# Attention and quantised feed-forward: one stack per side, fp32 projections, another order of the stages

**Profile.** One profiled execution on the slowest core, in us unless ns is written; L12 is line 12 of the kernel. 1 busy time (PEld: TensorE's weight loads), 2 busy tenths in 40 slices (PEclk: granted clock), 3 DMA queues, 4 the chain that ended last, 5 costly groups with the idle time before them and its releaser, 6 DMA issues.

```text
span 231.9 us, 5240 instructions
## 1 busy us (share of the span) xinstructions
PE 195.9 (84%) x1663; PEld 138.3 (60%) x1667; DVE 170.6 (74%) x409; ACT 132.2 (57%) x283; POOL 116.7 (50%) x125
## 2 busy tenths in 40 slices
PE   7763985799589996999799959998999779888881
PEld 2531763667347774787577837865778556546540
DVE  5881778367938685798799966988999598654583
ACT  2621331487419862886499627864986568686111
POOL 7758259125632486448654855386548612340530
PEclk9998599799959997999999988999999999999998
DMA  6999996969992969596689495977987585100111
GB/s 176 337 269 130 133 132 105 143 93 126 123 137 42 130 105 153 69 131 106 153 138 115 98 180 76 133 112 164 130 108 116 130 131 67 45 1 3 45 45 45
DMA packets 29954, 27.11 MB, mean 117 GB/s; under 512 B 3568, under 2 KB 29936, under 8 KB 29936
## 3 DMA queue, kind: packets, MB, share of 16 engines
q1 hardware_dynamic: 29936, 26.89, 72.6%
HBM read 5.77 MB, written 2.10 MB: 34 GB/s over the span
## 4 chain that ended last, share of the span: by engine, by line
PE 36%; DVE 18%; DMA 17%; SPq 12%; issue 8%; ACT 5%; POOL 3%; DVEq 0%; ACTq 0%; POOLq 0%
DMA ksm<-kp 14%; SPq L333 8%; PE ps_m L908 8%; PE ps_s L880 6%; PE ps_m L840 6%; PE ps_t L896 6%; DVE negmax L669 5%; PE ps_m L830 4%; PE ps_m L926 3%; SPq L346 2%; SPq L347 2%; DMA bk_s<-in_bk 2%; PE ps_m L868 2%; DVE z L701 1%; POOL qp L423 1%
## 5 line engine op out<-in xcount | busy, mean ns | idle before, releaser
L669 DVE TENSOR_REDUCE negmax<-ps_s 128x2 f32<-128x512 f32 x128 | 85.2, 684 | 35.6 <-PE ps_s L880 35.0
L592 ACT ACTIVATE probs<-ps_t 128x512 f32<-128x512 f32 x128 | 74.2, 592 | 44.7 <-PE ps_t L896 44.4
L880 PE MATMUL ps_s<-ksm,qsm 112*128 112x256 bf16 x256 | 51.7, 288 | 17.9 <-DMA ksm<-kp 14.0
L896 PE MATMUL ps_t<-qst,kst 98*128 98x256 bf16 x256 | 50.9, 282 | 3.0 <-DMA qst<-shift_lo 2.4
L880 PEld LDWEIGHTS ps_s<-ksm,qsm 112*128 112x128 bf16 x256 | 25.0, 102 | 26.1 <-issue 13.8
L908 PE MATMUL ps_m<-probs,vx 128*32 128x256 f32 x512 | 35.5, 396 | 1.2 <-ACT probs L592 1.1
L896 PEld LDWEIGHTS ps_t<-qst,kst 98*128 98x128 bf16 x256 | 19.9, 100 | 21.5 <-issue 11.8
L418 POOL TENSOR_TENSOR rstd<-ve,half_neg 128x2 f32<-128x2 f32 x16 | 11.1, 696 | 35.3 <-DVE ve L609 35.3
L439 POOL TENSOR_TENSOR ctx_t<-ctx_s,ctx_cut 128x512 fp32r<-128x512 f32 x8 | 10.2, 1277 | 26.2 <-DVE ctx_cut L624 26.2
L445 POOL TENSOR_TENSOR onT_t<-onT,onT_cut 128x512 fp32r<-128x512 f32 x7 | 9.4, 1338 | 27.3 <-DVE onT_cut L624 27.3
L908 PEld LDWEIGHTS ps_m<-probs,vx 128*32 128x32 f32 x512 | 13.8, 110 | 14.0 <-issue 8.3
(11 more groups left out here) (105 smaller groups left out, 360.4 us busy)
## 6 DMA issues: line engine op xcount, KB each, us to landing
qst<-qp SPq DMA_DIRECT2D x48, 128.0 KB, 5.1
kst<-kp SPq DMA_DIRECT2D x48, 128.0 KB, 4.9
qsm<-qp SPq DMA_DIRECT2D x24, 128.0 KB, 4.3
ksm<-kp SPq DMA_DIRECT2D x24, 128.0 KB, 4.1
ctx_s<-in_ctxT SPq DMA_DIRECT2D x8, 256.0 KB, 4.0
out<-x_s SPq DMA_DIRECT2D x7, 256.0 KB, 2.2
x_s<-in_x SPq DMA_DIRECT2D x1, 1536.0 KB, 7.9
x_s<-in_x SPq DMA_DIRECT2D x2, 256.0 KB, 3.3
```

What stands on the lines that cost most here:

```text
L592: nc.scalar.activation(probs[:, s % RING, :], ps_t[s % 2][:].rearrange("p k q -> p (k q)"), ACT.Exp, scale=SCALE).then_inc(exp_done, 1)
L669: nc.vector.tensor_reduce(negmax[:, h // TURN, s, h % TURN:h % TURN + 2], scored[:], axis=AX.X, op=ALU.max, negate=True).then_inc(s_read, 1)
L880: last = nc.tensor.matmul(ps_s[filled_bank][:, j, :], qsm[b.par][0:SMALL_ROWS, h, s * P:(s + 1) * P], ksm[b.par][0:SMALL_ROWS, h, :], star ...
L896: last = nc.tensor.matmul(ps_t[h % 2][:, k, :], kst[b.par][0:STACK, h, k * P:(k + 1) * P], qst[b.par][0:STACK, h, :], start=True, stop=True)
```

**Starting point.**

| what | value |
| --- | --- |
| median of 3 runs | 233.84 us (232.49 to 235.65) |
| span of the profiled execution | 231.9 us |
| TensorE matmul busy | 195.9 us (84%) |
| VectorE busy | 170.6 us (74%) |
| ScalarE busy | 132.2 us (57%) |
| GpSimd busy | 116.7 us (50%) |
| DMA queue of the kernel | 26.89 MB, 72.6% of 16 engines |
| row maxima (L669), 128 instructions | 85.2 us busy, 684 ns each |
| exponentials (L592), 128 instructions | 74.2 us busy, 592 ns each |
| filler products with zeros (L812) | 57 into `ps_t`, 6 into `ps_m` |

**Reference program.**

```python
def xattn(query, key, value, ...):
    q = split_heads(query @ Wq + bq)
    k = split_heads(key @ Wk + bk)
    v = split_heads(value @ Wv + bv)
    attn = softmax(einsum('bhqd,bhkd->bhqk', q, k) * SCALE)
    x = einsum('bhqk,bhkd->bhqd', attn, v)
    return x.transpose(0, 2, 1, 3).reshape(B, Nq, C) @ Wo + bo

def ffn(x, ternary_weight, bias, act_scale):
    scale = maximum(act_scale, 1e-05)
    x_dq = clip(round(x / scale), -127, 127) * scale
    return einsum('bsi,oi->bso', x_dq, ternary_weight - 1.0) + bias

x = x + xattn(layernorm(x), ctx_1024, ctx_1024, ...)
x = x + ffn(layernorm(x), ...)                           # all in fp32
```

**Modification.**

- The small stacks are gone. Both score passes read `qst` and `kst`: the first pass their 96 rows of six terms, the second all 98 rows. These stacks and `vx` are three deep.
- A term's rows lie six partitions apart (`t:CORE:TERMS`) instead of side by side.
- K, V and the output are projected in plain fp32. The cuts, heads and tails of the context, of the weights and of the attention output are gone.
- The schedule starts one iteration earlier (-3), with the normalisation of batch i+3. K is projected at the start of an iteration, both halves of V are projected in the same iteration as K and Q of their batch, and the stack of `prep` is written in the iteration that projects it. Inputs are loaded batch by batch. The loop is unrolled, and the order of all stages stands in tables.
- A table entry of `PE_AT` holds the step, the batch offset and the shared bank.
- The maxima of 8 heads and both token halves are turned in one transpose to 16 x 128, where there were two to 8 x 256.
- The list of filler products is empty; the nine at the start stay.

```diff
-SMALL = 3
-ZERO_ROWS = P // 2
-SMALL_ROWS = ZERO_ROWS + SMALL * HD
+LIVE = 3
...
-FIRST, LAST = -2, BATCHES + 1
-LOOP = (2, 6)
+FIRST, LAST = -3, BATCHES + 1
...
+PE_AT = {      
+    "k": (0, 2, 1),
+    "pv3": (2, -1, 2),
+    "max1": (1, 0, 0),
+    "xnT": (3, 2, 1),
+    "norm0": (4, -1, 2),
+    "norm1": (5, -1, 1),
+    "q": (5, 2, 0),
+    "pv0": (7, 0, 2),
+    "onT": (8, -1, 0),
+    "v": (6, 2, 1),
+    "xqT": (9, -2, 2),
+    "max0": (10, 1, 0),
+    "pv1": (10, 0, 1),
+    "y": (12, -1, 0),
+    "bias": (12, 0, 2),
+    "ffn": (12, -2, 2),
+    "pv2": (15, 0, 2),
+}
+SECOND = {"k": 0, "q": 5, "v": 8, "y": 14}
...
+POOL_AT = {
+    "stats2": 0, "k_mid": 1, "k_lo": 2, "q_mid": 3, "q_lo": 4, "ones": 8, "stats1": 6, "x2b": 5, "xbo": 7,
+}
+SP_AT = {
+    "shift1": 1, "k": 2, "q": 3, "late": 5, "shift0": 4, "x": 0, "ctx": 6, "out": 7,
+}
+IDLE = {}
...
-        qst, kst = two("qst", [P, HEADS, SEQ], BF16), two("kst", [P, HEADS, SEQ], BF16)
-        qsm, ksm = two("qsm", [P, HEADS, SEQ], BF16), two("ksm", [P, HEADS, SEQ], BF16)
+        qst, kst = several(LIVE, "qst", [P, HEADS, SEQ], BF16), several(LIVE, "kst", [P, HEADS, SEQ], BF16)
...
-                    sp.dma_start(dst[b.par][block_rows(t), :, :], parts[name][b.par][order[t]][:]).then_inc(stacks_in[b.par], 16)
+            def stack(name, dst, order, b):
+                wait(sp, t_done, HEADS * (b - LIVE + 1))
+                for made, part in ((hi_made, 0), (mid_made, 1), (lo_made, 2)):
+                    sp.wait_ge(made[name], b + 1)
+                    for t in [t for t in range(TERMS) if order[t] == part]:
+                        sp.dma_start(dst[b % LIVE][t:CORE:TERMS, :, :],
+                                     parts[name][b % 2][part][:]).then_inc(stacks_in[name][b % LIVE], 16)
...
-                    last = nc.tensor.matmul(ps_s[filled_bank][:, j, :], qsm[b.par][0:SMALL_ROWS, h, s * P:(s + 1) * P],
-                                            ksm[b.par][0:SMALL_ROWS, h, :], start=True, stop=True)
+                    last = nc.tensor.matmul(ps_s[n % S_BANKS][:, j, :], qst[b % LIVE][0:CORE, h, s * P:(s + 1) * P],
+                                            kst[b % LIVE][0:CORE, h, :], start=True, stop=True)
...
-                for s in range(ST):
-                    last = nc.tensor.transpose(ps[f"max{g}"][0:TURN, s * P:(s + 1) * P], negmax[:, g, s, :], ident[:])
-                last.then_inc(filled[f"max{g}"], 1)
+                nc.tensor.transpose(ps[f"max{g}"][0:ST * TURN, 0:P], negmax[:, g].rearrange("p h s -> p (h s)"),
+                                    ident[:]).then_inc(filled[f"max{g}"], 1)
...
-                        project_k(s - 8, i)
+                        project("k", wk_s, ctx_s[prep % 2], 0, prep)
...
-                            project_tokens("y", (onT_h, onT_t), (wo_h, wo_t), s - 11, i)
+                        tokens_out("y", onT, wo_s, 0, last)
...
-                        project_tokens("v", (ctx_h, ctx_t), (wv_h, wv_t), 0, i + 1)
+                        tokens_out("v", ctx_s[prep % 2], wv_s, 0, prep)
...
-                        stay_fast({(FIRST, 0): 2, (FIRST, 4): 3, (FIRST, 13): 12, (FIRST, 15): 10, (BATCHES, 1): 4, (BATCHES, 4): 4, (BATCHES, 6): 2, (BATCHES, 15): 14}.get((i.n, s), 0))
+                    stay_fast(IDLE.get((i, s), 0))
```

More of the change, by code:

```diff
@@ L69, with here @@
 TWO_ONES = float(np.uint32(0x3F803F80).view(np.float32))
[L70 to L85, removed]
+S_BANKS = 3
+FIRST, LAST = -3, BATCHES + 1
+def here(b):
+    return 0 <= b < BATCHES
 def wait(engine, sem, value):
-    if not isinstance(value, int) or value > 0:
+    if value > 0:
@@ L91, in wait @@
         engine.wait_ge(sem, value)
-SHARED = (
[3 rows of a table removed]
[L100 to L125, removed]
@@ new lines, with fills, filled_before @@
+SP_AT = {
+    "shift1": 1, "k": 2, "q": 3, "late": 5, "shift0": 4, "x": 0, "ctx": 6, "out": 7,
+}
+IDLE = {}
+BIAS_AT = 0
+def fills(bank):
+    kinds = sorted((k for k in PE_AT if PE_AT[k][2] == bank), key=lambda k: PE_AT[k][0])
+    return [(k, i + PE_AT[k][1]) for i in range(FIRST, LAST + 1) for k in kinds
+            if (i == BIAS_AT if k == "bias" else here(i + PE_AT[k][1]))]
+FILLS = [fills(n) for n in range(3)]
+def filled_before(kind, b):
+    row = FILLS[PE_AT[kind][2]]
+    at = row.index((kind, b))
+    return row[at - 1] if at else None
@@ L169, in sb, with several @@
             return stack_.enter_context(nc.sbuf_tensor(name, shape, dt))
-        def two(name, shape, dt=F32):
-            return [sb(f"{name}{n}", shape, dt) for n in range(2)]
+        def several(count, name, shape, dt=F32):
+            return [sb(f"{name}{n}", shape, dt) for n in range(count)]
         def bank(name, shape, dt=F32):
@@ L267, in build @@
         bv_wide_made, bias_filled, bias_made = sem("bv_wide_made"), sem("bias_filled"), sem("bias_made")
-        stacks_in, small_in = ([sem(f"{w}_in{par}") for par in range(2)] for w in ("stacks", "small"))
+        stacks_in = {n: [sem(f"{n}_stack_in{at}") for at in range(LIVE)] for n in "qk"}
         s_done, s_read, shift_hi_made, shift_made = sem("s_done"), sem("s_read"), sem("shift_hi_made"), sem("shift_made")
@@ L320, in _ @@
[L320 to L340, removed]
-                    sp.dma_start(dst[b.par][block_rows(t), :, :], parts[name][b.par][order[t]][:]).then_inc(stacks_in[b.par], 16)
+            load_x(1)
+            load_context(1)
+            def late_loads():
+                weights(wo_s, wo).then_inc(late_in, 16)
+                weights(wf_i, wfT).then_inc(late_in, 16)
+                sp.dma_start(bo_s[:], over_partitions(bo)).then_inc(late_in, 16)
+                sp.dma_start(bf_s[:], over_partitions(bf)).then_inc(late_in, 16)
+                sp.dma_start(scale_in[:], over_partitions(act_scale)).then_inc(late_in, 16)
@@ L345, in shift_rows @@
                 heads = slice(g * TURN, (g + 1) * TURN)
-                sp.dma_start(qst[b.par][CORE:CORE + 1, heads, :], shift_hi[:, g, :]).then_inc(shift_in[g], 16)
-                sp.dma_start(qst[b.par][CORE + 1:CORE + 2, heads, :], shift_lo[:, g, :]).then_inc(shift_in[g], 16)
+                for row, part in ((CORE, shift_hi), (CORE + 1, shift_lo)):
+                    sp.dma_start(qst[b % LIVE][row:row + 1, heads, :], part[:, g, :]).then_inc(shift_in[g], 16)
             def iteration(i):
-                new, last, prep, fed = i + 1, i + -1, i + 2, i + -2
@@ L378, in _ @@
-            schedule(sp, iteration)
+                new, prep, fore, fed = i + 1, i + 2, i + 3, i - 2
+                for step in range(max(SP_AT.values()) + 1):
+                    if step == SP_AT["shift1"] and here(i):
+                        shift_rows(i, 1)
+                    if step == SP_AT["k"] and here(prep):
+                        stack("k", kst, K_PARTS, prep)
+                    if step == SP_AT["q"] and here(prep):
+                        stack("q", qst, Q_PARTS, prep)
+                    if step == SP_AT["shift0"] and here(new):
+                        shift_rows(new, 0)
+                    if step == SP_AT["late"] and prep == 0:
+                        late_loads()
+                    if step == SP_AT["x"] and here(fore) and fore > 1:
+                        load_x(fore)
+                    if step == SP_AT["ctx"] and here(fore) and fore > 1:
+                        load_context(fore)
+                    if step == SP_AT["out"] and here(fed):
+                        if fed == BATCHES - 1:
+                            for s in range(ST):
+                                sp.wait_ge(out_made, ST * fed + s + 1)
+                                sp.dma_start(out_d[:, fed, s], x_s[:, fed, s]).then_inc(stored, 16)
+                        else:
+                            sp.wait_ge(out_made, ST * (fed + 1))
+                            sp.dma_start(out_d[:, fed], x_s[:, fed]).then_inc(stored, 16)
@@ L379, in _ @@
+            for i in range(FIRST, LAST + 1):
+                iteration(i)
             sp.wait_ge(stored, 16 * (BATCHES - 1 + ST))
@@ L484, in _ @@
-            schedule(pool, iteration)
+            def iteration(i):
+                last, prep, fore, fed = i - 1, i + 2, i + 3, i - 2
+                for step in range(max(POOL_AT.values()) + 1):
+                    if step == POOL_AT["stats2"] and here(fed):
+                        power(ve2, ve2_made, rstd2_made, rstd2, fed, (tok_made, fed))
+                    if step == POOL_AT["k_mid"] and here(prep):
+                        mid_part("k", prep)
+                    if step == POOL_AT["k_lo"] and here(prep):
+                        lo_part("k", prep)
+                    if step == POOL_AT["q_mid"] and here(prep):
+                        mid_part("q", prep)
+                    if step == POOL_AT["q_lo"] and here(prep):
+                        lo_part("q", prep)
+                    if step == POOL_AT["ones"] and prep == 1:
+                        pool.wait_ge(lo_made["q"], 2)
```

(205 more changed lines are left out.)

498 lines of the change are left out of this document (143 added, 355 removed), and 3 rows, old and new, of the table SHARED.

**Outcome.** New time over old: 0.937, so faster.

The kernel after took 218.62 us (217.15 to 222.45, four runs), beside 233.17 us (231.68 to 235.65, four runs) for the kernel before on the same chip: a ratio of 0.937, with a 95% interval of 0.931 to 0.943. Ratios leave out executions in a slower state, such as that of 222.45 us, with a granted clock of 0.911 beside 0.926 to 0.950 in the other three; medians and ranges keep them. The profiled execution spans 216.6 us.

A forecast was written before the change was run, and what follows sets the result against it. TensorE, busy 84% of the 231.9 us span, was taken to lead, with its interruptions worth most. Sum: 233.8 - 12 - 2.6 - 5 + 7.4 + 2 = 223.6 us; predicted 223.5 us, range 211 to 234 us.

The forecast's parts named there:

- the stack is written an iteration ahead, K comes first and a quarter of the bytes go: six of seven waits, 12 us: TensorE's first scores of a batch wait 14.0 us in seven waits for the small stack; six go, 12 us less.
- the first wait remains: One of TensorE's seven waits for the stack stays, since batch 0 now needs all twelve blocks instead of six.
- plain fp32 costs 0.16 us for each of 46 halves, 7.4 us: On TensorE, half a projection takes 0.87 us in fp32 instead of 0.71 us as three fp32r products; 7.4 us more.
- 16 fewer transposes, 2.6 us: 16 transposes fewer save 2.6 us, at 0.66 us for four.
- fewer gaps return 5 us by the clock: Granted clock was 0.92 beside a wait for the small stack, 1.00 in the next stretch; fewer gaps may return 5 us.
- 2 us for the ends without filler: Filler products go except nine at the start; a lower clock at the ends of the run is charged 2 us.
- The way to a slower kernel: Full Q stack arrives late, waits stay, fp32 adds 7.4 us, missing filler lowers the clock: 241 us; slower by over 2%, 0.11.

**Why the prediction was right, and where its reason was not.**

The forecast was 223.5 us, with 211 to 234 us as its range, and a kernel faster by over 2% as the likely outcome. It took 218.62 us, ratio 0.937 (0.931 to 0.943). The direction and the range held; the cause that carried the sum did not. So the time came out near the forecast by luck: the edit that made the gain stood in the sum at nothing.

**The main cause is where the rows of a transfer lie.** Each transfer of 128 KB writes 16 rows of the stack. Side by side they took 4.1 to 5.1 us to land in the kernel before; six partitions apart, 2.4 us in the kernel after. With this one edit and nothing else, the old kernel took 217.7 us instead of 232.8 us, the whole gain. With this one edit undone, the new kernel took 237.6 us, more than the old one. In the old kernel the edit took 6.6 us of TensorE's waits for the small stack away, 2.4 us of its waits for the row of the maxima, and 5.4 us of its busy time, at a mean granted clock of 0.980 instead of 0.944. The prediction didn't price the edit at all.

**Step "the stack is written an iteration ahead, K comes first and a quarter of the bytes go: six of seven waits, 12 us".** This is the step that failed. TensorE's waits for the stack did shrink, from 14.0 us in seven waits to 5.8 us in one, but depth, order and fewer bytes did not turn that into time. With these three and the rows side by side, the six later waits for the stack were gone too, and yet the kernel took 237.6 us: TensorE waited 10.9 us for the first stack and 10.7 us for the rows of the maxima, 21.6 us in all. Those rows are 4 KB each and stood in the queue behind the stack's transfers. The depth moved the waits from one reader to another; shorter transfers removed them. The row of the profile that could have told is the queue's: 72.6% of sixteen engines for 26.89 MB is 6.3 us of engine time per MB, and spreading the rows brought the old kernel to 0.475 x 216.4 / 26.89 = 3.8 us per MB with the same packets.

**Step "the first wait remains".** Right in kind. The sum left 2 us for it (14 less 12); it took 3.9 us before and 5.8 us after.

**Step "plain fp32 costs 0.16 us for each of 46 halves, 7.4 us".** The durations were right, 0.71 us for three fp32r products over two blocks and 0.87 us in fp32. Its effect on the time was about half: beside spread rows, fp32 projections in the old kernel took 221.5 us instead of 217.7 us, 3.8 us more. Beside the old rows they took 230.5 us instead of 232.8 us, with an interval of the ratio of 0.9805 to 0.9995, so no cost. Beside spread rows, TensorE was busy 5.5 us longer (190.5 to 196.0 us) and idle 1.7 us less. The removed cuts and tails shorten the chain into the stack, and they relieve VectorE, which worked 75.9 of 84 us with them and 69.9 us without in the middle of the run. That this is where the rest of the 7.4 us went was not tried. Product by product, the durations come to 0.87 / 2 = 0.435 us for one in fp32 of 256 columns (the trace records each in two), against 0.71 / 6 = 0.118 us for one in fp32r, a factor of 3.7.

**Step "16 fewer transposes, 2.6 us".** The busy time of this line on TensorE fell from 6.9 to 4.4 us, as forecast. Its part of the time was not measured alone.

**Step "fewer gaps return 5 us by the clock".** The granted clock rose from 0.84 to 1.00 in the window from 60 to 81 us, and from 0.92 to 1.00 in those from 81 to 102 and from 123 to 144 us: 21 x 0.16 + 2 x 21 x 0.08 = 6.7 us of full-speed time. From 30 to 50 us it fell, by 0.11 and 0.06 over 10 us each, 1.7 us. That leaves 5.0 us before the end of the run, so the size was fair. It came with the spread rows: with them alone the old kernel had 1.00 in all three windows as well.

**Step "2 us for the ends without filler".** It came to 2.9 us, 1.6 at the start and 1.3 at the end, where the clock was 0.76 in the last 16.6 us; the longer first wait for the stack lies in the part at the start. How much of it is the clock and how much the new order was not separated.

**The rest of the change.** The new kernel took 218.6 us, and the old one with spread rows and fp32 projections 221.5 us (ratios 0.937 and 0.956 to the kernel before, with intervals that don't overlap). One stack, depth, order, the 16 x 128 maxima and the unrolled loop bring this difference of about 3 us together, and no run takes them one by one. It is about what fp32 costs, and so the whole change ends where the spread rows alone do (217.7 us).

**The way to a slower kernel** that the prediction named was a stack that arrives late, 241 us. With the rows side by side the time came near that (237.6 us), through the first stack (10.9 instead of 5.8 us) and more through the row of the maxima (10.7 instead of 1.2 us), and not through a late stack in every batch.

**What to carry to other kernels.**

When a kernel waits for transfers, divide the queue's engine time by its MB before planning around the wait: if one kind of transfer writes a few neighbouring partitions and the figure is high (6.3 us here, beside 3.8 us with spread rows), try the same bytes on every other partition first (the landing times of 4.7 and 5.5 us became 2.5 and 2.4 us here), since rows of a matmul's contraction may stand in any order as long as both sides agree. Price every line of a diff, above all the one that looks like mere layout. And when a schedule is changed to hide a transfer, look at who stands behind it in the same queue: the wait may only change its reader, as here to that of the 4 KB rows (10.7 us).

**What the runs showed of the hardware.**

- A transfer of 128 KB in packets of under 2 KB into 16 neighbouring partitions landed in 4.7 us (K) and 5.5 us (Q), into 16 partitions two apart in 2.5 and 2.4 us, six apart in 2.4 and 2.4 us, all medians in the new kernel. The queue's shares were 56.9%, 32.9% and 33.3%, with the same 23616 packets.
- In queue time, rows in neighbouring partitions took 56.9% of 236.5 us, 135 us, and rows two apart 32.9% of 219.3 us, 72 us. Rows six apart took 33.3% of 216.6 us, also 72 us, so there no further gain was seen. What in the hardware makes the first step is not shown.
- Single issues on SyncE took far longer than the median of 0.60 us: for the blocks of Q's stack up to 1.97 us with the rows side by side, and up to 1.41 us with rows six apart. What holds them back is not shown.
- Transfers of 4 KB queued behind those of 128 KB took 3.5 us to land (median of seven in the middle of the run with the rows side by side), against 1.8 us with rows six apart.
